# Sixteen-head attention: the scores leave the PSUM banks through ScalarE and are clipped on GpSimd

## The diff under test

ScalarE copies the scores from the two banks to the tile `clipped`, and signals `scores_kept`. GpSimd then clips that tile in place, after a multiply of one column into a tile of its own. VectorE keeps the maxima. TensorE's next scores for a bank pair wait for ScalarE's copy instead of the clip. On GpSimd the clip of step s + 1 stands ahead of the subtraction of step s; on ScalarE the copy of step s + 2 stands ahead of the exponential of step s + 1.

```diff
@@ -868,9 +868,10 @@
             probsT = cut(8 * P, KEYS).rearrange("p (h s) -> p h s", h=8)
             minus_max = [cut(8) for _ in range(2)]
             sums = [cut(16) for _ in range(2)]
-            inverse = cut(16)
+            inverse, here_p = cut(16), cut(1)
             oT, inverse_wide, turned_inverse = cut(P), cut(P), cut(P)
             assert off[0] <= 12288
+            kept_ok = sig("scores_kept")
 
             ctx_ok = sig("ctx_group_ready")
             q_made, k_made, q_ok, k_kept, k_ok = sig("q_made"), sig("k_made"), sig("q_ready"), sig("k_kept"), sig("k_ready")
@@ -897,6 +898,13 @@
                         pool.tensor_tensor(probs[s % 4].rearrange("p (h k) -> p h k", h=8), clipped[s % 2].rearrange("p (h k) -> p h k", h=8),
                                            wide(minus_max[s % 2], KEYS), ALU.add).then_inc(shifted.sem, 1)
 
+                    def clip(g, s, first=False):
+                        if not first:
+                            pool.wait_ge(*clip_ok(g * STEPS_G + s))
+                        pool.wait_ge(*kept_ok(g * STEPS_G + s + 1))
+                        pool.tensor_tensor(here_p, ones[:, 0:1], ones[:, 0:1], ALU.mult)
+                        pool.tensor_scalar(clipped[s % 2], clipped[s % 2], clamp, -clamp, ALU.min, ALU.max).then_inc(clip_ok.sem, 1)
+
                     def mask(g, pair):
                         pool.wait_ge(*k_kept(2 * g + pair + 1))
                         pool.tensor_tensor(kT[pair % 2], k_raw.unsqueeze(1).to_broadcast([P, 4, 2 * KEYS]), wide(quad[:], 2 * KEYS),
@@ -904,6 +912,10 @@
 
                     def group(g, first=False, more=True):
                         for s in range(STEPS_G):
+                            if s + 1 < STEPS_G:
+                                clip(g, s + 1)
+                            elif more:
+                                clip(g + 1, 0)
                             if not first or s >= 4:
                                 pool.wait_ge(*p_turned(g * STEPS_G + s - 3))
                             shift(g, s)
@@ -916,6 +928,7 @@
                                                    w["bo"][:].unsqueeze(1).to_broadcast([P, G, P]), ALU.add).then_inc(bias_added.sem, 1)
 
                     mask(0, 0)
+                    clip(0, 0, first=True)
                     group(0, first=True)
                     with pool.Fori(1, NG - 1) as g:
                         group(g)
@@ -944,7 +957,7 @@
                             pe.wait_ge(*q_ok(2 * g + s // 4 + 1))
                             pe.wait_ge(*k_ok(2 * g + s // 4 + 1))
                         if not first:
-                            pe.wait_ge(*clip_ok(m - 1))
+                            pe.wait_ge(*kept_ok(m - 1))
                         for h in range(2):
                             r = 32 * (2 * half + h)
                             ins = pe.matmul(pairs[s % 2][:, h, 0:4 * KEYS], qT[s // 4 % 2][r:r + 32, j * P:(j + 1) * P],
@@ -1050,6 +1063,13 @@
                         act.wait_ge(*oT_ok(g * G + j))
                         act.copy(turned_inverse, v_bank[:, 2 * P:3 * P]).then_inc(inverse_turned.sem, 1)
 
+                    def keep_scores(g, s, first=False):
+                        m = g * STEPS_G + s
+                        act.wait_ge(*s_made(m + 1))
+                        if not first:
+                            act.wait_ge(*shifted(m - 1))
+                        act.copy(clipped[s % 2].rearrange("p (i k) -> p i k", i=2), pairs[s % 2][:, :, 0:4 * KEYS]).then_inc(kept_ok.sem, 1)
+
                     def exponentials(g, s):
                         act.wait_ge(*shifted(g * STEPS_G + s + 1))
                         act.activation(probs[s % 4], probs[s % 4], ACT.Exp).then_inc(exp_ok.sem, 1)
@@ -1057,6 +1077,10 @@
                     def group(g, first=False, more=True):
                         for s in range(STEPS_G):
                             j, half = divmod(s, 2)
+                            if s + 2 < STEPS_G:
+                                keep_scores(g, s + 2)
+                            elif more:
+                                keep_scores(g + 1, s + 2 - STEPS_G)
                             if s + 1 < STEPS_G:
                                 exponentials(g, s + 1)
                             elif more:
@@ -1082,6 +1106,8 @@
                     queries_keys(0, 0, first=True)
                     act.wait_ge(*v_zeroed(1))
                     values(0, 0, first=True)
+                    keep_scores(0, 0, first=True)
+                    keep_scores(0, 1, first=True)
                     exponentials(0, 0)
                     group(0, first=True)
                     with act.Fori(1, NG - 1) as g:
@@ -1092,11 +1118,8 @@
                 def _(dve):
                     def maxima(g, s, first=False):
                         m = g * STEPS_G + s
-                        dve.wait_ge(*s_made(m + 1))
                         if not first:
                             dve.wait_ge(*shifted(m - 1))
-                        dve.tensor_scalar(clipped[s % 2].rearrange("p (i k) -> p i k", i=2), pairs[s % 2][:, :, 0:4 * KEYS],
-                                          clamp, -clamp, ALU.min, ALU.max).then_inc(clip_ok.sem, 1)
                         dve.wait_ge(*clip_ok(m + 1))
                         dve.tensor_reduce(minus_max[s % 2], clipped[s % 2].rearrange("p (h k) -> p h k", h=8), AX.X, ALU.max,
                                           negate=True).then_inc(max_ok.sem, 1)
@@ -1171,7 +1194,7 @@
                 s.close(2 * NG)
             for s in (v_made, v_ok, oT_ok, wo_made, x_ok, pv_made, inverse_steps, inverse_ok, inverse_made, inverse_turned):
                 s.close(B)
-            for s in (s_made, clip_ok, max_ok, shifted, exp_ok, sums_ok, p_turned, pT_ok):
+            for s in (s_made, kept_ok, clip_ok, max_ok, shifted, exp_ok, sums_ok, p_turned, pT_ok):
                 s.close(NG * STEPS_G)
             v_zeroed.close(1)
```

## The computation

```python
q = (query @ Wq + bq).reshape(B, Nq, H, D).transpose(0, 2, 1, 3)      # H = 16, D = 8
k = (key_value @ Wk + bk).reshape(B, Nkv, H, D).transpose(0, 2, 1, 3)
v = (key_value @ Wv + bv).reshape(B, Nkv, H, D).transpose(0, 2, 1, 3)
attn = jnp.einsum('bhqd,bhkd->bhqk', q, k) * scale
attn = jnp.clip(attn, -CLAMP, CLAMP)                                  # CLAMP = 10000.0
attn = jax.nn.softmax(attn, axis=-1)
x = jnp.einsum('bhqk,bhkd->bqhd', attn, v).reshape(B, Nq, Cq)
return x @ Wo + bo
```

## Baseline

| what | value |
|---|---|
| median of 3 runs | 2975.51 us |
| the profiled execution, its own time | 2970.88 us |
| span of the profile | 2968.9 us |
| mean granted TensorE clock over the span | 0.893 |
| TensorE busy | 2475.0 us (83%) |
| VectorE busy | 1552.9 us (52%) |
| ScalarE busy | 1002.4 us (34%) |
| GpSimd busy | 1211.1 us (41%) |
| the clips of this attention (line 1098), first and last start | 1058.0 and 1324.4 us |

### Profiler output for the unedited kernel

How to read it: one execution, slowest core, us unless ns; L and a number is a source line. 1 busy time by engine, 2 the same in 40 slices (tenths; PEclk the granted TensorE clock), 3 DMA queues, 4 the chain that set the end, 5 groups by cost and what they waited for, 6 DMA issues and landing times. The chain is left out here.

```text
span 2968.9 us, 38284 instructions
## 1 busy us (share of the span) xinstructions
PE 2475.0 (83%) x10966; PEld 1422.8 (48%) x10966; DVE 1552.9 (52%) x4006; ACT 1002.4 (34%) x2038; POOL 1211.1 (41%) x1112
## 2 busy tenths in 40 slices
PE   0799699999999978886979977999999766667555
PEld 0688544444444445554458864444444333337223
DVE  2798522222222289984368854222322588861655
ACT  0455322222222246551235532222222355540111
POOL 0882144444444465542430012444444555540331
PEclk9899799999999989996989988999999866665775
DMA  7000010000000030001200001100111000003001
GB/s 179 1 0 2 3 36 27 26 25 25 25 25 26 13 91 1 0 0 31 85 1 0 0 1 33 33 32 32 32 32 33 3 1 0 0 24 90 0 0 29
DMA packets 67328, 73.84 MB, mean 25 GB/s; under 512 B 13809, under 2 KB 40188, under 8 KB 67228
## 3 DMA queue, kind: packets, MB, share of 16 engines
q1 hardware_dynamic: 64083, 66.51, 8.2%
q10 hardware_dynamic: 3120, 6.29, 0.7%
q0 software_dynamic: 48, 0.13, 0.0%
HBM read 70.29 MB, written 2.62 MB: 25 GB/s over the span
## 5 line engine op out<-in xcount | busy, mean ns | idle before, releaser
L1451 POOL TENSOR_TENSOR big_b<-big_b 128x512 f32<-128x512 f32 x288 | 363.7, 1267 | 463.9 <-PE psum L1353 334.0
L1429 DVE TENSOR_TENSOR big_b<-big_b,psum 128x512 f32<-128x512 f32 x296 | 203.5, 687 | 555.9 <-PE psum L1369 531.6
L1403 ACT ACTIVATE big_b<-psum 128x512 f32<-128x512 f32 x296 | 176.8, 597 | 572.5 <-PE psum L1367 571.9
L1451 POOL TENSOR_TENSOR big_a<-big_a 128x512 f32<-128x512 f32 x192 | 242.6, 1267 | 310.2 <-PE psum L1353 237.7
L1429 DVE TENSOR_TENSOR big_a<-big_a,psum 128x512 f32<-128x512 f32 x200 | 137.6, 688 | 374.7 <-PE psum L1369 362.6
L1353 PE MATMUL psum<-big_b,big_a 128*128 128x512 f32 x512 | 262.6, 595 | 3.7 <-POOL big_b L1451 3.7
L1367 PE MATMUL psum<-xnT,big_a 128*128 (+1 forms) x512 | 262.5, 594 | 1.0 <-DVE big_b L1323 1.0
L1369 PE MATMUL psum<-xnT,big_a 128*128 (+1 forms) x512 | 262.3, 594 | 0.0
L1403 ACT ACTIVATE big_a<-psum 128x512 f32<-128x512 f32 x200 | 119.4, 597 | 387.5 <-PE psum L1367 386.9
L516 POOL TENSOR_TENSOR all_rstd<-all_spread,minus_half 128x4 f32<-128x4 f32 x64 | 65.7, 1074 | 427.0 <-DVE all_spread L475 427.0
L1353 PE MATMUL psum<-big_a,big_b 128*128 128x512 f32 x400 | 205.3, 595 | 3.7 <-POOL big_a L1451 3.5
(11 more groups left out here) (347 smaller groups left out, 4680.0 us busy)
## 6 DMA issues: line engine op xcount, KB each, us to landing
big_b<-expert_weights SPq DMA_DIRECT2D x64, 256.0 KB, 3.1
big_a<-expert_weights SPq DMA_DIRECT2D x64, 256.0 KB, 3.2
big_b<-expert_weights SPq DMA_DIRECT2D x64, 128.0 KB, 3.1
big_a<-kernel_pad SPq DMA_DIRECT2D x8, 1024.0 KB, 10.0
big_a<-in_L_ffn_w_gate_dram ACTq DMA_DIRECT2D x1, 2048.0 KB, 12.3
big_a<-in_L_ffn_w_up_dram ACTq DMA_DIRECT2D x1, 2048.0 KB, 17.5
out_dram<-x SPq DMA_DIRECT2D x8, 256.0 KB, 2.3
big_a<-in_L_ffn_down_w_dram SPq DMA_DIRECT2D x1, 1536.0 KB, 8.3
```

The costliest lines, as they stand in the source:

```text
L1403: act.activation(acted[c % 2], gate_bank[c % 2][:, :], ACT.Silu).then_inc(silu_ok.sem, 1)
L1429: dve.tensor_tensor(product[c % 2], acted[c % 2], up_bank[c % 2][:, :], ALU.mult).then_inc(prod_ok.sem, 1)
L1451: ins = pool.tensor_tensor(hidden[c % 3], product[c % 2], weight[k % RING], ALU.mult)
```

## Measured

Slower: a run takes 7.2% more time than it did.

The changed kernel took 3187.27 us, the median of 4 runs (3184.2 to 3190.16), against 2974.47 us for the kernel before, measured beside it: a ratio of 1.0716, 95% interval 1.0697 to 1.0734. It is slower by 213 us. The profiled execution took 3186.99 us, its span is 3185.3 us.

What follows compares the result with a forecast made beforehand. Bound: ScalarE and GpSimd waiting in turn, 2.5 + 1.0 move + 0.2 multiply + 1.8 clip + 1.79 shift + 0.2 handing over, 7.5 us a step. About 212 us more over 64 steps and 8 for TensorE gave 3195 us, range 3125 to 3285.

Steps and rivals of the forecast that it cites:

- The pace before: In the stage of 64 half-tile steps, VectorE sets the pace, busy 32.12 of 34 us; a step takes 4.17 us.
- the ring: ScalarE's work and move and GpSimd's multiply, clip and shift wait in turn, nothing overlapped: 7.5 us a step.
- The clip's size: GpSimd's clip of one step's scores was estimated at 1.1 to 2.7 us, likeliest 1.8.
- TensorE's slack: TensorE has slack in the stage; a lower granted clock at under half busy adds some 8 us in all.
- The sum: A 7.5 us step is 3.3 us more in each of 64 steps, about 212 us, plus some 8 for TensorE.
- ScalarE's old work: ScalarE's work in a step before the change, taken as 2.5 us of the 7.5 us step.
- the handing over: Passing work between engines in a step, taken as about 0.2 us of the 7.5 us step.
- The way to the other side: Engines run ahead of one another, TensorE limits at 3.7 us a step: about 30 us less, 2945 us; faster 0.02.
- Busy sums: Each engine's work in a step added up without waits; these alone would leave TensorE first, at 3.7 us a step.

## Review

### Why the prediction was right, and where its terms were not

The main cause is the order of the work: on GpSimd the clip of step s + 2 stands ahead of the subtraction of step s + 1. The clip waits for ScalarE's move of s + 2, the move stands behind ScalarE's exponential and copies, and the next exponential waits for the subtraction. ScalarE and GpSimd take turns, in a ring of waits. With only that order on GpSimd turned round, and every instruction kept, the kernel took 3049.07 us in place of 3187.27, which is 138 of the 213 us. What makes up the other 75 us is in part open.

- **The pace before.** The prediction took VectorE as the limit, at 4.17 us a step, with ScalarE and GpSimd idle nearly half of the time. That was a right reading: VectorE was 94% busy, a step took 4.23 us. That relieving it would bring nothing, as the ring sets a longer step, came true too: VectorE fell to 39% busy and the step grew to 7.52 us.
- **The ring.** The prediction said that nothing in the ring overlaps, 7.5 us a step, and forecast 3195 us. The trace shows the ring: in 400 us ScalarE's work (176 us), its wait for GpSimd (159) and its waits for TensorE (68) make up all the time. With the clip put back on VectorE and the move left on ScalarE, one run took 2988.8 us against 2972.73, so the move by itself is not the cause.
- **The clip's size was wrong.** The prediction estimated 1.8 us, from an equality test on half as many columns that takes 1.41 us and an add of the same size that takes 1.79; the clip took 0.99, two operations in one pass. That is 0.8 us a step too much, some 52 us of the sum. With its arithmetic left out, the kernel took 3101.1 us, still 128 us over the kernel before: the clip's own time is not the main cause either.
- **TensorE's slack was wrong.** The prediction gave it 8 us in all. ScalarE waited 1.27 us a step for it, about 81 us over 64 steps. Two things were shown to have a part in this. TensorE issues the next scores behind the product for the values, which itself waits for ScalarE: issuing the scores first in a quarter of the steps saved 13 us (3174.31 us). And the idle TensorE was granted less clock, 0.67 where it had 1.00; four scores matmuls took 1.97 us in place of 1.07. Giving it 12 useless transposes in most steps raised the clock to 0.84 and also saved 13 us (3174.27 us). The rest of the 81 us was not taken apart, and in both runs ScalarE's wait for transposed probabilities grew (from 18.6 to 27.8 and to 32.3 us in 400), which took back part of the gain.
- **The sum.** ScalarE's old work (2.35 us for the 2.5 assumed: 3.31 us of work in a step less 0.96 for the move) and the handing over (hardly any for 0.2) were also somewhat smaller. Of the forecast step about 1.15 us was not there, and about as much that was there had not been counted. The time came out 8 us from the forecast because these errors cancelled; the ring was right, the split of its terms was not.
- **The way to the other side**, that the engines run ahead of one another and TensorE sets 3.7 us a step, did not happen, and even with the ring opened, by GpSimd's order turned round, the kernel stayed at 3049.07 us. The trace of that kernel shows a second chain, from maxima over projection, scores, move and clip to the next maxima, 5.31 us long, and scores that wait 1.6 us for GpSimd's mask multiply in every fourth step. That these set what is left was not tried.

On GpSimd the Trainium skill, "GPSIMD Engine Reference", section "4.1 Engine selection", says that operations with one input run at roughly line rate and those with two about half as fast as on VectorE. This case agrees in part. With two inputs GpSimd is slower, but by less: 1.79 us for the subtraction, where a multiply of the same form on VectorE, 128 x 960 in SBUF in another layer, took 1.16 us (median of 64), so 1.5 times as long. With one input the clip took 0.99 us on GpSimd, about 1 ns a column, and 0.68 us on VectorE. The equality test, 1.41 us on 480 columns with one input, does not fit. Where they differ, the measurements decide.

### What to carry to other kernels

When work moves to idle engines, write down for each engine what stands ahead of what, and follow one item round: if a new instruction stands ahead of an old one and waits for an engine that waits for that old one, the two engines take turns, however idle both were. Busy sums did not show this here: they left TensorE first, at 3.7 us a step, and a step took 7.52. Look for it in the waits as two engines that each wait for the other by about the other's work, and try the order first, since it costs no instruction. Here the TensorE that the ring left idle added a part of its own, at a granted clock of 0.67 where it had 1.00.

### What the runs showed of the hardware

- GpSimd's min-and-max pass over 128 x 960 in SBUF took 0.99 us, its equality test on 128 x 480 1.41 us: half as many columns took longer, so between these two passes the operation outweighed the number of columns.
- VectorE clipped the same 128 x 960 scores in 0.68 us in place in SBUF (a mean of 64), against 1.15 us from PSUM to SBUF.
- Useless work on TensorE, 576 transposes that nobody reads, made the kernel 13 us faster: in the middle of the stage the granted clock was 0.67 without and 0.84 with it. The Trainium skill, "TensorE: Matmul & The Clock Gate", section "What's actually happening", says that the throttled state is the default and activity releases it; the two runs agree.
